# A quarter of x ahead of A, and A's scale computed ahead of the waits for x

**Trace summary.** The page is one execution under the profiler, slowest core; times in us unless marked ns, Lnnn a source line. Parts: engine busy times, 40 slices in busy tenths (PEclk is TensorE's granted clock), DMA queues, the critical chain, the costliest instruction groups (busy, mean ns, idle before and its releaser), DMA issues.

```text
span 255.1 us, 4876 instructions; the slowest of 8 cores (251.7 to 255.1 us)
## 1 busy us (share of the span) xinstructions
PE 245.1 (96%) x1702; PEld 149.9 (59%) x1702; DVE 197.5 (77%) x373; ACT 177.2 (69%) x307; POOL 131.8 (52%) x225
## 2 busy tenths in 40 slices
PE   8379999999999999999999999999999999999994
PEld 5268999999789754444344343444344444444594
DVE  0067999999999889799897992979984277996571
ACT  2039979898688789976694799938937879235521
POOL 2002334057730423628796873574774905999900
PEclk9769999999999999999999999999999999999999
DMA  6999999991799463996879979589629400029644
GB/s 139 190 334 292 307 207 260 292 319 69 191 155 407 137 148 83 259 294 229 175 268 283 315 210 316 168 212 327 202 36 293 167 3 0 3 44 348 205 146 166
DMA packets 17736, 52.30 MB, mean 205 GB/s; under 512 B 2224, under 2 KB 2864, under 8 KB 17712
## 3 DMA queue, kind: packets, MB, share of 16 engines
q1 hardware_dynamic: 17712, 51.99, 69.6%
HBM read 47.78 MB, written 4.19 MB: 204 GB/s over the span
## 4 chain that ended last, share of the span: by engine, by line
PE 91%; DMA 4%; DVE 1%; POOL 1%; SPq 0%; issue 0%; DVEq 0%; ACT 0%; POOLq 0%
PE z L1467 22%; PE z L1470 21%; PE z L1469 21%; PE hb L1352 6%; PE tp L1332 6%; DMA xo<-x_nat 4%; PE red L1424 3%; PE hb L1354 3%; PE z L1444 2%; PE z L1478 1%; PE z L1480 1%; PE z L1479 1%; PE z L1364 1%; PE tp L1470 0%; PE tp L1467 0%
## 5 line engine op out<-in xcount | busy, mean ns | idle before, releaser
L1470 PE MATMUL z<-yt_hi,w_lo 128*128 128x512 f16 (+2 forms) x320 | 103.7, 334 | 0.0
L1469 PE MATMUL z<-yt_lo,w_hi 128*128 128x512 f16 (+2 forms) x320 | 103.7, 334 | 0.0
L1467 PE MATMUL z<-yt_hi,w_hi 128*128 128x512 f16 (+2 forms) x320 | 102.9, 334 | 0.0
L565 POOL TENSOR_TENSOR xo<-xo 128x1024 f32<-128x1024 f32 x16 | 37.5, 2364 | 31.0 <-DVE xo L1109 19.4
L1467 PEld LDWEIGHTS z<-yt_hi,w_hi 128*128 128x128 f16 x320 | 31.1, 99 | 28.3 <-issue 3.4
L1470 PEld LDWEIGHTS z<-yt_hi,w_lo 128*128 128x128 f16 x320 | 31.3, 98 | 25.3
L1469 PEld LDWEIGHTS z<-yt_lo,w_hi 128*128 128x128 f16 x320 | 31.3, 98 | 24.2
L529 POOL TENSOR_SCALAR ve<-mv 128x2 f32<-128x2 f32 (+1 forms) x20 | 7.2, 358 | 59.2 <-DVE mv L954 49.9
L951 DVE BATCH_NORM_STATS2 bn<-xo 128x6 f32<-128x512 f32 x48 | 30.1, 674 | 3.8 <-DMA xo<-x_nat 3.8
L951 DVE BATCH_NORM_STATS2 bn<-xr 128x6 f32<-128x512 f32 x48 | 30.3, 673 | 0.0
L1107 DVE SCALAR_TENSOR_TENSOR xo<-xo,rstd 128x1024 f32<-128x1024 f32 x12 | 19.3, 1606 | 9.1 <-ACT xo L727 9.1
(11 more groups left out here) (145 smaller groups left out, 406.9 us busy)
## 6 DMA issues: line engine op xcount, KB each, us to landing
xo<-x_nat SPq DMA_DIRECT2D x31, 512.0 KB, 7.5
xr<-x_nat SPq DMA_DIRECT2D x31, 512.0 KB, 8.9
w_raw<-w_t SPq DMA_DIRECT2D x16, 512.0 KB, 8.9
xr<-x_t SPq DMA_DIRECT2D x16, 256.0 KB, 6.4
out_t<-xo SPq DMA_DIRECT2D x15, 256.0 KB, 4.3
g<-a_t SPq DMA_DIRECT2D x2, 512.0 KB, 6.9
xo<-x_nat SPq DMA_DIRECT2D x2, 256.0 KB, 11.3
xr<-x_nat SPq DMA_DIRECT2D x2, 256.0 KB, 11.3
```

Of the source, the lines that this page charges most:

```text
L565: q.tensor_tensor(second, second, first, ALU.add).then_inc(s_fold, 1)
L1467: mm(out, w_hi[:, w, ks], yt_hi[:, k, cols], start=(k == 0 and (start == 0 or f == GROUPS - 1)), stop=False)
L1469: mm(out, w_hi[:, w, ks], yt_lo[:, k, cols], start=False, stop=False)
L1470: mm(out, w_lo[:, w, ks], yt_hi[:, k, cols], start=False, stop=False)
```

**Timings so far.**

| | us |
|---|---|
| median of three runs | 256.47 (256.32 to 256.92) |
| the profiled execution, slowest core | 256.91 |
| its span on the profiled core (core 1) | 255.1 |
| spans of the eight cores | 251.7 to 255.1 |
| busy: PE / DVE / ACT / POOL | 245.1 / 197.5 / 177.2 / 131.8 |
| idle of PE for the first 10 warming matmuls of L1486, ended by the landing of x | 2.6 |
| idle of PE for A's gram matmuls (L1364), ended by the landing of A | 2.1 |

**Computes.**

```python
xn = _layernorm(x)                       # x: (2, 2048, 2048), over the last axis
# attention: for each position l, a softmax over the 2 x 2 scores of the two batch entries
q = transpose(xn, (2, 0, 1))
s = xn + transpose(softmax(q @ q.T / sqrt(c)) @ q, (1, 2, 0))
# ffn: a dense layer plus 8 low-rank experts weighted by sparsemax
base_out = xn @ W_base.T + b_base
weights = sparsemax(xn @ W_router.T + b_router)
h = einsum('bsd,edr->bser', xn, lora_A)
expert_out = einsum('bser,bse,ero->bso', h, weights, lora_B)
return x + s * silu(base_out + expert_out)
```

**Patch.** The transfer of the first quarter of tile 0 (its own columns, 0 to 511) is issued first of all, then A's two halves with the router, then the other quarters in the same order as before. On VectorE the scale of A and the router is computed ahead of both halves of tile 0's statistics instead of between them. On TensorE the total over the partitions comes directly behind A's gram matmuls instead of behind ten warming matmuls that wait for the first quarter of x.

```diff
@@ sync
+            load_first(0, 0)
             load_a(1)
             load_a(0)
-            load_first(0, 0)
             load_first(1, 1)
             load_first(0, 1)
             load_first(1, 0)
@@ vector
             gram_sum_aug()
+            scales(0, 2, [64, 42])
             stats(0, 0)
-            scales(0, 2, [64, 42])
             stats(0, 1)
             aug_lo(0)
             normalise(0)
@@ tensor
             warm(30)
             gram_aug(0)
             gram_aug(1)
+            total_aug()
             warm(10, s_xo[0], 16)
-            total_aug()
             pe.wait_ge(s_ident, 1)
             warm(12, s_xr[0], 16)
             warm(10, s_mv, 1)
```

**After the run.** The kernel needs nearly the same time, 0.46% more.

The change made the kernel slower: 257.89 us in the median against 256.87 us before in the same comparison, a ratio of 1.0046 with a 95% interval of 1.0029 to 1.0062. Set against the kernel before a second time, the changed kernel came out at 1.0067 (1.0048 to 1.0085). The forecast was 255.8 us, in a range of 254.8 to 256.8. The ratios leave out runs in which a die ran at a lower clock than the other.

The account below looks back on a forecast made before the run. The prediction took TensorE, gapless from 22.3 us, to set the end, so the start decides. Aggregation near 17.7 instead of 18.44 us saves 0.7 us: 256.47 - 0.7 = 255.8 us, range 254.8 to 256.8.

Parts of the forecast that it names:

- What bounds the kernel: TensorE shows no idle time from 22.3 us to the tail, so the start decides when the continuous work begins.
- The sum: Start of the kernel: A near 11.0 us, scale near 15.1, aggregation near 17.7 instead of 18.44; 0.7 us saved.
- the last link: From tile 0's aggregation to the end: nearly all of the 0.7 us saved reaches the end, as TensorE is gapless.
- A's delay: DMA at the start: 262 KB of x ahead of A at 140 to 200 GB/s lands A 1.3 to 1.9 us later.
- The prediction's way to the other side: Start: quarter moves at 90 GB/s, A 2.9 us later, statistics 0.5 later, full clock regained later: 257.2 us; slower 0.15.
- The start of the aggregation: VectorE, tile 0: four quarters of statistics, 2.6 us, behind the scale at 15.1; aggregation near 17.7 us instead of 18.44.
- The clock: TensorE before the gram: longer idling delays full clock, granted 0.62 at the gram before; only in the 257.2 us case.
- the forecast's gain: Start: taking the wait for x out of A's chain saves 0.7 us, or 1.5 us if A were hardly delayed.

**Why the prediction was wrong.**

**What bounds the kernel: right.** The prediction said that TensorE has no gap from the first transposes to the tail, so that their start carries over to the end. In eight kernels the mean time from the first transposes to the end was 232.8 to 233.2 us, while their mean start went from 20.20 to 23.14 us. In single cores it held less well: with the quarter of x ahead of A and the old order of the computation, one core lost 1.8 us near 140 us to a late tile of x, and it was the slowest.

**The main cause: the quarter of x ahead of A makes A late, TensorE idles until its clock falls, and the warming matmuls (whose results nobody reads) then run at the low clock and hold the transposes.** With the quarter ahead, A's gram matmuls started at 10.68 us instead of 8.30 in the mean of the cores. From there the slowest core's chain of waits ran over gram, diagonal sums and total to 52 warming matmuls, 7.88 us long, and straight into the transposes at 22.92 us; the statistics of x, on which the prediction had put the whole sum, were not on that chain. With A put back first and the new order of the computation kept, the kernel was faster than before, ratio 0.9978 (0.9966 to 0.9991), where the whole change gave 1.0046 (1.0029 to 1.0062), and 1.0067 (1.0048 to 1.0085) in a second comparison. So with the new computation the transfer order costs 0.7 to 0.9%, some 1.7 to 2.3 us of 257; with the old one its cost was 0.25% and not settled (1.0025, 0.999 to 1.0061).

**The step that failed, in the slowest core.** The sum ran: A at 11.0 us, gram 1.45, scale ready near 15.1, aggregation (the end of tile 0's statistics) at 17.7 instead of 18.44, and the 0.7 us gained there carried over to the end. In the slowest core of after the gram started at 11.18 us, close to the forecast, but it took 2.00 us; the scale was ready at 15.85 and the aggregation started at 18.29, still 0.15 us ahead of the slowest core of before. Then the last link broke: the first transposes started 1.44 us behind the start of the normalisation instead of 0.87, at 22.75 us instead of 22.31, and the span grew from 255.1 to 255.5. In a second profile of the changed kernel the hold was longer: two cores started their transposes 2.05 and 2.10 us behind the normalisation and reached spans of 256.3 us, and the slowest core had 256.6. Two terms were at fault: the gram at the clock of before, and warming matmuls put at nothing between the normalisation and the transposes.

**A's delay: mis-sized for the other cores.** The prediction divided 262 KB by 140 to 200 GB/s and got 1.3 to 1.9 us. The rates between 2.4 and 7.2 us also held slices of 294 and 389 GB/s, and their mean was 214, which would have given 1.2 us. Measured, the gram came 2.4 us later in the mean of the cores (10.68 - 8.30), with a wide spread: 1.0 us in core 1, from which the forecast was read, 3.2 us in core 6 (6.97 to 10.21) and 4.0 us in core 4 (7.16 to 11.18). In the slowest core of before the stretch behind A ran at 88 to 113 GB/s from 7.2 to 10.2 us; in the slowest core of after a stretch of 38 to 99 GB/s lay at the front from 2.4 to 6 us, ahead of A. The prediction's way to the other side named such a stretch, a delay of 2.9 us, later statistics and a clock that comes back later; that is near to what happened in the mean of the cores, and it had a small chance. That a transfer issued ahead delays those behind it agrees with the Trainium skill, "DMA: Bandwidth & Descriptors", section "Queues, rings and completion order": on each of the DMA engines descriptors are consumed in ring order. Bytes over one common rate is still not the law here: a second quarter ahead of A moved the gram by only 0.41 us more.

**The start of the aggregation: read from one core.** The forecast set 17.7 us against 18.44, the slowest core of before. For that core it was even too careful: core 1 aggregated at 16.97 us after the change, started its transposes at 21.35 instead of 22.31, and its span fell from 255.1 to 254.2. But core 4, the quickest of before, started its transposes at 22.75 instead of 18.87 us and became the slowest. Over all eight cores the aggregation had started at 16.91 us, and after the change at 17.57: 0.66 us later instead of 0.7 earlier. Four of the cores had been 1.9 to 3.5 us ahead of the slowest (14.99 us in the fastest). The change made the quick cores late, and the spread of the spans shrank from 251.7 to 255.1 to 253.9 to 255.5 us. (Which cores are quick differs from one execution to the next, so only the spread, and not the single core, is the kernel's.)

**The warming matmuls: a step that was missing.** The prediction counted on the transposes following the normalisation as before. But the move of the total ahead of ten warming matmuls puts all 52 of them between total and transposes. In the slowest core they ran from 14.90 us and took 8.02 us. The first 22 ran at a granted clock of 0.50 and lasted past the end of the aggregation at 18.55 us, and the 30 that wait for the aggregation came behind them; so the transposes started 1.44 us behind the start of the normalisation, where 0.87 is what the tile needs. In the mean of the cores that wait grew from 0.94 to 1.46 us. Without eight of the 52 it was 0.93 us; the ratio was then 1.0028 (1.0012 to 1.0045), whose interval lies below that of the second comparison (1.0067) and overlaps that of the first (1.0046), so what this is worth in time is not settled. The same hold explains why the new computation with A first gained only 0.66 us at the transposes from an aggregation 1.2 us earlier.

**The clock: named as a risk, left out of the sum.** In the slowest core TensorE now idles 4.36 us before the gram, and its clock was granted at 0.50 to 0.52 from 9 to 18.8 us, 1.2 of 2.4 GHz; the gram took 2.00 us instead of 1.45. The kernel before sees the low clock too, but for less long: the mean granted clock of the eight cores fell from 0.989 to 0.982. With 35 more warming matmuls at the very start, so that it had work while A was under way, the mean clock read 0.998 to 1.000 in every profiled core, the gram took 1.14 us in the mean (1.77 without) and the 52 warming matmuls took 6.0 us in a core where the changed kernel needed 8.0. The transposes then started 0.87 us behind the normalisation in all eight cores, at 21.04 us in the mean: 1.0 us ahead of the changed kernel and only 0.2 us behind the kernel before, although the gram came 2.9 us later than before. So most of what the mean of the cores lost went through the low clock. This agrees with the Trainium skill, "TensorE: Matmul & The Clock Gate", section "Part 1: The HAM clock gate": the default is the throttled state and activity releases it. Yet the time did not come below that of before: the ratio was 1.0024 (0.9998 to 1.005), and over the timed executions the mean span was 0.2 us above before but the slowest span 0.7 us.

**What was right in the forecast's gain.** Computing the scale ahead of the waits for x does take a wait out of the chain. It pays only where A is there early: with A first 0.2% faster than before; with the quarter of x first the ratio was 1.0025 (0.999 to 1.0061) with the old order of the computation and 1.0046 or 1.0067 with the new.

**What stays open.** What makes the slow stretch of DMA was not tried: after the change four cores moved 60 to 89 GB/s between 3 and 5.4 us, the others 178 to 283, and A was late in both (gram at 10.21 to 11.18 us). How much of the loss in the slowest core, which is what the metric counts, comes from the start and how much from single cores that wait later, as the one near 140 us, isn't settled: with the clock kept the mean span is almost that of before and the slowest is not.

**What to carry to other kernels.**

Before a transfer is moved ahead of another, do the sum for all cores, not only the slowest: a core that was quick can become the one that counts. Do not trust one common rate: here the first 262 KB ahead of A cost 2.4 us in the mean and the next 0.41. Filler matmuls are not free once they stand on the path from the latest input to the first real work: their time should be counted at the low clock, which here a longer wait ahead of them brought about. And when a change reorders transfers and computation together, try each alone; here one gained and the other lost more.

**What was not expected of the hardware.**

- A second quarter of x (262 KB) ahead of A cost 0.41 us at the gram, the first 2.4 us. The slow stretch at the front carried some 0.3 to 0.4 MB in both cases (69 and 81 GB/s over 4.8 us in one core), and the rate behind it was 355 GB/s with two quarters in front and 250 with one.
- After the change the cores fell into two groups at the start: cores 0, 3, 4 and 7 moved 60 to 89 GB/s between 3 and 5.4 us, the others 178 to 283.
- At a granted clock near 0.5 ten warming matmuls took 2.31 us and at full clock 1.27 us; the f32 total over the partitions took 0.56 and 0.36 us for its second pair.
- The first warming matmuls of the program are slow although their clock reads 1.00: in the slowest core of before 14 of them fill the 2.8 us from 1.2 to 4 us, 0.20 us each, about as long as at 0.50 later. The column cannot be taken at its word there.
